# Gate rows loaded by DMA instead of multiplied out on TensorE, and gated activations kept in PSUM, in a fused transformer stack

### What is the reference?

```python
aff = jax.nn.softmax(x @ Wr + br, axis=-1)
vals, idx = jax.lax.top_k(aff, K)
gates = jnp.sum(jax.nn.one_hot(idx, E, dtype=x.dtype) * vals[..., None], axis=-2)
...
def step(acc, p):
    W1, B1, W2, B2, g = p
    h = _gelu(x @ W1 + B1)
    return (acc + g[..., None] * (h @ W2 + B2), None)
```

### What does the change do?

The table of gates is turned on TensorE to a row per expert, evicted, and saved to DRAM (`save_gates`). From the fourth entry of each layer on (`BY_PE = 3`, both halves `LOADED`) the row of a gate is not spread by a matmul: a DMA reads it back, broadcast to all partitions, into one of four slots in `qst`, issued when the entry four earlier has its gated hidden values. The product with the gate, which stood in SBUF (`hid`), is written into the PSUM bank where the spread gate stood; ScalarE's and VectorE's splitting read it there. Plain experts use four such banks (4 to 7) and four slots of `act_out`, gated ones two banks. Waits change with it: TensorE's up product of a plain unit waits for ScalarE (`act`) instead of VectorE (`hid`), and a refill of the ring waits for the weights' splitting (`wdown`) instead of the down product (`y`). Some semaphores now run across layers.

```diff
-        act_out, hid = pT[:, 0:2, :], pT[:, 2:4, :]
+        act_out, hid = pT[:, 0:4, :], pT[:, 2:4, :]
...
+        gate_rows = pT[:, 7, 0:S]
+        gate_slot = [qst[:, k, :].bitcast(f32) for k in range(RING)]
+        gd = [nc.dram_tensor(f"gates{L}", (EP, N), f32, kind="Internal").ap() for L in range(4)]
...
+        BY_PE = 3
+        LOADED = {True: (0, 1), False: (0, 1)}
+        loads = [[2 * len(range(BY_PE + (k - BY_PE) % RING, ROUTE[L]["ENT"], RING)) if L < 2 else
+                  len(range(BY_PE + (k - BY_PE) % RING, ROUTE[L]["ENT"], RING)) for k in range(RING)] for L in range(4)]
+        loads_before = [[sum(loads[M][k] for M in range(L)) for k in range(RING)] for L in range(4)]
...
+        def rows_loaded(L, k, before):
+
+            return 16 * loads_before[L][k] + (32 if L < 2 else 16) * before
+
+        def gate_bank(glu, kept):
+
+            return 6 + kept % 2 if glu else 4 + kept
...
+                halves = LOADED[L < 2]
+                cut = slice(halves[0] * HALF, N)
+
+                def load_gates(e, k):
+                    if L < 2:
+                        for side in range(2):
+                            sp.dma_start(gate_slot[k][64 * side:64 * side + 64, cut],
+                                         gd[L][bass.ds(2 * e + side, 1), cut].broadcast_to([64, N - cut.start])).then_inc(gate_in[k], 16)
+                    else:
+                        sp.dma_start(gate_slot[k][:, cut],
+                                     gd[L][bass.ds(e, 1), cut].broadcast_to([P, N - cut.start])).then_inc(gate_in[k], 16)
+
+                def save_gates():
+                    sp.wait_ge(rows_out, L + 1)
+                    for j in range(4):
+                        sp.dma_start(gd[L].rearrange("e (a j n) -> j e a n", a=NHALF, j=4)[j],
+                                     gate_rows[EP * j:EP * (j + 1), :].rearrange("e (a n) -> e a n", a=NHALF)).then_inc(rows_saved, 16)
+
+                def first_gates():
+                    sp.wait_ge(rows_saved, 64 * (L + 1))
+                    for e in range(BY_PE, RING):
+                        load_gates(e, e)
+
...
+                    save_gates()
+                    save_keys(2)
                     shift_windows()
+                    for K in (1, 3):
+                        sp.wait_ge(k_saved[K], 48)
+                    first_gates()
...
+                if L > 0:
+                    save_gates()
+                    first_gates()
+
+                def refill(e, behind, k):
+                    sp.wait_ge(M["wdown"], behind + 1)
+                    if L > 1:
+                        sp.wait_ge(M["act"], 2 * behind + 2)
+                    sp.dma_start(ring[:, k, 0:cols], w[e, :, :]).then_inc(ring_in[k], 16)
+                    sp.wait_ge(M["hid"], 2 * behind + 2 + UP_AHEAD)
+                    load_gates(e, k)
+
                 with sp.Fori(0, n // RING - 1) as i:
                     for k in range(RING):
-                        sp.wait_ge(M["y"], 2 * RING * i + 2 * (k + 1) + UP_AHEAD)
-                        sp.dma_start(ring[:, k, 0:cols], w[RING * i + RING + k, :, :]).then_inc(ring_in[k], 16)
+                        refill(RING * i + RING + k, RING * i + k, k)
                 for e in range(n - n % RING, n):
-                    sp.wait_ge(M["y"], 2 * (e - RING) + 2 + UP_AHEAD)
-                    sp.dma_start(ring[:, e % RING, 0:cols], w[e, :, :]).then_inc(ring_in[e % RING], 16)
+                    refill(e, e - RING, e % RING)
...
+            def turn_rows(L):
+                pe.wait_ge(rt["tab"], L + 1)
+                for hf in range(NHALF):
+                    pe.transpose(PS[:, 1, S + hf * P:S + (hf + 1) * P],
+                                 wtab[:, 4 * hf:4 * hf + 4, :].rearrange("p t e -> p (t e)"), ident)
...
-                def up(unit, entry, slot, hf):
+                def up(unit, entry, slot, hf, first=False):
 
                     if hf == 0:
                         pe.wait_ge(M["wup"], entry + 1)
-                    pe.wait_ge(M["gated"] if glu else M["hid"], unit + 1)
+                    if glu:
+                        pe.wait_ge(M["gated"], unit + 1)
+                    elif first:
+                        pe.wait_ge(M["hid"], unit + 1)
+                    else:
+                        pe.wait_ge(M["act"], unit - 1)
                     c = slice(hf * HALF, (hf + 1) * HALF)
                     mm = product(PS[:, 2 + hf, :], slot % 2, slice(0, P), xhi[:, c], xlo[:, c], True)
                     if glu:
                         mm = product(PS[:, 4 + hf, :], slot % 2, slice(P, 2 * P), xhi[:, c], xlo[:, c], True)
                     mm.then_inc(M["up"], 1)
 
-                def spread(unit, entry, hf):
-
-                    pe.wait_ge(M["hid"], unit + 1)
+                def spread(unit, entry, kept, first=False):
+
+                    hf = kept % 2
+                    if first:
+                        pe.wait_ge(M["hid"], kept % 2 + 1)
+                    else:
+                        pe.wait_ge(M["lo"], unit - (1 if glu else 3))
                     if glu:
                         w = pick64[:, bass.ds(entry * P, P)]
                     else:
                         w = pick[:, bass.ds(entry, 1)].broadcast_to([PARTS * EP, P])
-                    pe.matmul(PS[:, 6 + hf, :], w, wT[:, hf * HALF:(hf + 1) * HALF],
+                    pe.matmul(PS[:, gate_bank(glu, kept), :], w, wT[:, hf * HALF:(hf + 1) * HALF],
                               start=True, stop=True).then_inc(M["spread"], 1)
...
+                turn_rows(L)
                 turn_weights(L)
+                pe.wait_ge(rt["wT"], 2 * (L + 1))
                 for hf in range(NHALF):
+                    if hf == 1:
+                        pe.wait_ge(rows_out, L + 1)
...
-                    spread(u + 2, u // 2 + 1, u % 2)
+                    if u // 2 + 1 < BY_PE or u % 2 not in LOADED[glu]:
+                        spread(u + 2, u // 2 + 1, (u + 2) % KEPT, first=(u + 2 < (2 if glu else 4)))
...
-                            spread(u + 2, RING * i + k + 1, hf)
+                            if hf not in LOADED[glu]:
+                                spread(u + 2, RING * i + k + 1, (2 * k + hf + 2) % KEPT)
...
+                act.activation(gate_rows, PS[:, 1, S:2 * S], ACT.Copy).then_inc(rows_out, 1)
...
-                def unit(u, slot, hf):
+                def unit(u, slot, kept, first=False):
+                    hf = kept % 2
                     act.wait_ge(M["up"], u + 1)
-                    act.wait_ge(M["gated"] if glu else M["hid"], u + 1)
+                    if glu:
+                        act.wait_ge(M["gated"], u + 1)
+                    elif not first:
+                        act.wait_ge(M["hid"], u - 1)
                     bias = 0.0 if glu else ring[:, slot, 2 * P:2 * P + 1]
-                    act.activation(act_out[:, hf, :], PS[:, 2 + hf, :], func, bias=bias).then_inc(M["act"], 1)
+                    act.activation(act_out[:, hf if glu else kept, :], PS[:, 2 + hf, :], func, bias=bias).then_inc(M["act"], 1)
 
                 def first_part(u, kept, first=False):
-                    hf = kept % 2
                     act.wait_ge(M["hid"], u + 1 + UP_AHEAD)
                     if not first:
                         act.wait_ge(M["y"], u + 1 + UP_AHEAD - KEPT)
-                    act.activation(hid_hi[:, kept, :], hid[:, hf, :], ACT.Copy).then_inc(M["hi"], 1)
+                    act.activation(hid_hi[:, kept, :], PS[:, gate_bank(glu, kept), :], ACT.Copy).then_inc(M["hi"], 1)
...
-                def unit(u, kept, hf_first=False, first=False):
+                by_dma = LOADED[glu]
+
+                def spreads(e, hf):
+
+                    return 2 * BY_PE + (e - BY_PE) + 1 if len(by_dma) == 1 and not (isinstance(e, int) and e < BY_PE) else 2 * e + hf + 1
+
+                def unit(u, e, kept, gate):
                     hf = kept % 2
+                    started = isinstance(u, int)
+                    o = PS[:, gate_bank(glu, kept), :]
                     dve.wait_ge(M["act"], u + 1)
-                    if not hf_first:
-                        dve.wait_ge(M["lo"], u - 1)
-                    src = act_out
                     if glu:
-                        dve.tensor_tensor(hid[:, hf, :], act_out[:, hf, :], PS[:, 4 + hf, :],
-                                          ALU.mult).then_inc(M["gated"], 1)
-                        src = hid
-                        if not first:
+                        src = hid[:, hf, :] if gate is None else o
+                        if not (started and u < 2):
+                            dve.wait_ge(M["lo"], u - 1)
+                        dve.tensor_tensor(src, act_out[:, hf, :], PS[:, 4 + hf, :], ALU.mult).then_inc(M["gated"], 1)
+                        if not (started and u == 0):
                             second_part(u - 1, (kept - 1) % KEPT)
                         dve.wait_ge(M["gated"], u + 1 + UP_AHEAD)
```

(86 more changed lines are left out.)

### What did one profiled run look like?

The page is one execution under the profiler, slowest core; times in us unless marked ns, Lnnn a source line. Parts: engine busy times, 40 slices in busy tenths (PEclk is TensorE's granted clock), DMA queues, the critical chain, the costliest instruction groups (busy, mean ns, idle before and its releaser), DMA issues.

```text
span 679.7 us, 11675 instructions
## 1 busy us (share of the span) xinstructions
PE 622.9 (92%) x3531; PEld 437.2 (64%) x3555; DVE 506.3 (74%) x1287; ACT 368.4 (54%) x635; POOL 229.9 (34%) x438
## 2 busy tenths in 40 slices
PE   9898999888999799988997899999987999969996
PEld 6684777556776467745665467777665777645774
DVE  6868988879773488878535798888769888457886
ACT  6346554435667255425662477777642665624774
POOL 3212466331103026621121166766620000202672
PEclk9989999989999989999999899999998999998999
DMA  8254111010000001110002011111000000000111
GB/s 275 74 156 132 48 47 35 19 41 3 27 3 4 24 0 47 36 32 2 5 5 69 1 40 40 39 39 46 22 26 3 6 24 3 2 1 6 43 39 40
DMA packets 22446, 25.51 MB, mean 38 GB/s; under 512 B 4930, under 2 KB 19938, under 8 KB 22396
## 3 DMA queue, kind: packets, MB, share of 16 engines
q1 hardware_dynamic: 21820, 23.87, 12.0%
q10 hardware_dynamic: 576, 1.02, 0.4%
HBM read 20.58 MB, written 3.77 MB: 36 GB/s over the span
## 4 chain that ended last, share of the span: by engine, by line
PE 76%; DVE 14%; ACT 4%; issue 3%; DMA 1%; POOL 1%; DVEq 0%; SPq 0%; ACTq 0%
PE PS L673 13%; PE PS L675 12%; PE PS L674 12%; PE PS L695 5%; PE PS L905 5%; PE PS L813 4%; PE PS L516 4%; PE PS L888 4%; DVE negmax L1581 2%; PE PS L920 2%; DVE qst L1541 2%; DVE consts L1587 2%; PE PS L885 1%; PE PS L861 1%; ACT pT L1186 1%
## 5 line engine op out<-in xcount | busy, mean ns | idle before, releaser
L419 POOL TENSOR_TENSOR wpair<-ring,ones_col 128x128 fp32r<-128x128 f32 (+1 forms) x150 | 79.7, 531 | 160.2 <-PE PS L675 113.9
L1486 DVE TENSOR_TENSOR pT<-pT,PS 128x512 f32<-128x512 f32 x150 | 102.5, 684 | 28.7 <-ACT pT L1087 23.2
L1186 ACT ACTIVATE pT<-PS 128x512 f32<-128x512 f32 x160 | 92.0, 592 | 50.2 <-PE PS L888 40.9
L1492 DVE TENSOR_TENSOR hid_lo<-pT,hid_hi 128x512 fp32r<-128x512 f32 x150 | 108.5, 723 | 2.9 <-ACT hid_hi L1094 1.6
L1094 ACT ACTIVATE hid_hi<-pT 128x512 fp32r<-128x512 f32 x150 | 93.8, 625 | 22.7 <-DVE pT L1486 22.3
L421 POOL TENSOR_TENSOR wpair<-ring,wpair 128x128 fp32r<-128x128 f32 (+1 forms) x150 | 100.9, 673 | 11.7
L673 PE MATMUL PS<-hid_hi,wpair 128*128 128x512 f32 x150 | 85.9, 573 | 4.4 <-DVE hid_lo L1492 4.4
L673 PE MATMUL PS<-xhi,wpair 128*128 128x512 f32 x204 | 84.7, 415 | 2.1 <-DVE pT L1486 1.4
L1087 ACT ACTIVATE pT<-PS,ring 128x512 f32<-128x512 f32 x96 | 65.8, 688 | 36.7 <-PE PS L675 36.7
L675 PE MATMUL PS<-xhi,wpair 128*128 128x512 f32 x204 | 82.5, 404 | 0.0
L674 PE MATMUL PS<-xlo,wpair 128*128 128x512 f32 x204 | 82.3, 404 | 0.0
(11 more groups left out here) (233 smaller groups left out, 1129.1 us busy)
## 6 DMA issues: line engine op xcount, KB each, us to landing
ring<-in_mlp SPq DMA_DIRECT2D x48, 128.5 KB, 2.0
ring<-in_glu SPq DMA_DIRECT2D x27, 192.0 KB, 2.4
kz<-keys SPq DMA_DIRECT2D x36, 96.0 KB
keys<-qst SPq DMA_DIRECT2D x6, 512.0 KB, 3.6
qst<-kfull SPq DMA_DIRECT2D x96, 4.0 KB
wq<-in_wq SPq DMA_DIRECT2D x3, 256.0 KB, 3.6
x_res<-in_x SPq DMA_DIRECT2D x1, 512.0 KB, 4.8
ctx_tok<-in_ctx_tok SPq DMA_DIRECT2D x1, 512.0 KB, 6.2
```

What stands on the lines that cost most here:

```text
L419: pool.tensor_tensor(wpair[:, pair, 0, c], w, ones, ALU.mult).then_inc(M["wstep"], 1)
L1186: act.activation(pT[:, w % 8, :], PS[:, 2 + w % 2, :], ACT.Exp, scale=sc).then_inc(A["p"], 1)
L1486: dve.tensor_tensor(hid[:, hf, :], src[:, hf, :], PS[:, 6 + hf, :], ALU.mult).then_inc(M["hid"], 1)
L1492: dve.tensor_tensor(hid_lo[:, kept, :], hid[:, kept % 2, :], hid_hi[:, kept, :].bitcast(f32), ALU.subtract).then_inc(M["lo"], 1)
```

### How fast was the old version?

| | before |
|---|---|
| time, median of 3 (us) | 683.15 (681.99 to 683.82) |
| profiled execution, its own time / span (us) | 681.47 / 679.7 |
| PE busy | 622.9 us (92%) |
| DVE / ACT / POOL busy | 506.3 / 368.4 / 229.9 us |
| chain that ended last, by engine | PE 76%, DVE 14%, ACT 4% |
| chain, by line | L673 13%, L675 12%, L674 12%, L695 5% |
| chain within 385 to 493 us (experts of layer 2) | L673 27.3%, L675 26.6%, L674 26.2%, L695 13.4% |
| spread matmul L695 | 96 plain + 54 gated, median record 391 ns |
| DVE L1486 (gate product) | x150, mean 684 ns |
| ACT L1186, L1094, L1087 (plain) | mean 592, 625, 688 ns |
| loads `ring<-in_mlp` / `ring<-in_glu` | 128.5 KB in 2.0 us / 192.0 KB in 2.4 us |
| granted TensorE clock, mean | 0.975 |

### What did the forecast say?

The prediction took TensorE to set the pace in the expert loops, a plain unit every 1.63 us and a gated one every 2.30. Sum: 683.2 - 29 (removed matmuls) + 4 (added costs) = 658 us, range 651 to 671.

### Faster or slower?

Run time went down by 2.7%.

The changed kernel takes 664.84 us (median of 4, 663.48 to 666.34) against 683.26 us (median of 4) for the kernel before: ratio 0.9733, 95% interval 0.9707 to 0.9759, 18.4 us less. The profiled execution took 666.34 us (span 664.5), that of the kernel before 681.47 us (span 679.7), so the two traces differ by 15.2 us only, and what follows splits up those 15.2.

The account below looks back on a forecast made before the run.

Parts of the forecast that it names:

- The removed matmuls: Expert loops on TensorE: 126 spread matmuls (84 plain, 42 gated) go, about 0.23 us each, 29 us gained.
- The costs of the change: Per layer transposes, an eviction and TensorE's wait (0.5 us), 63 loads and a round trip: together 4 us given back.
- The round trip of the rows: Through memory before each layer's fourth entry: six units (8 to 12 us) should mostly cover it.
- Gated units with extra VectorE work: VectorE's three operations of 0.68 to 0.72 us come close to 2.07 us; a few gated units may gain less.
- DMA as the real risk: Plain entries load 512 + 128.5 KB every 2.8 us, 230 GB/s; against about 290 GB/s this should just fit.
- slower case: Broadcast loads land only every 4.8 us: plain entries cost 4.8 instead of 3.26 us, about 752 us; slower 0.07.
- Putting the product into PSUM: Takes an SBUF read out of VectorE's subtraction (0.723 us); counted as nothing.

### Why was the prediction right, and which of its terms were wrong?

The kernel went from 683.26 to 664.84 us. The main cause is that TensorE sets the pace in the expert loops and lost 126 matmuls there. With one spare matmul of the same kind put back into each of those 126 units, the kernel took 692.24 us instead of 664.84. With the gated product in PSUM and the new waits kept, but every gate spread on TensorE, it took 686.9, where the kernel before, timed beside it, took 682.45. So the whole gain comes from the spreads; the other half of the change costs a little.

- **The removed matmuls, forecast at 29 us (126 at 0.23 us).** Right in kind, too small. A unit became 0.26 us shorter in every layer (2.30 to 2.04 and 1.62 to 1.36), which is 33 us. Dividing a unit's time by its number of matmuls gave the spread an even share; the nine or six matmuls that are left pace at 0.227 us, the spread cost the rest. The profile had the sign: with a spread in front, the first matmul of a down product had a record of 573 ns on the average, against 395 for the others. The spare spread moved that long record to the up product.
- **The costs of the change (start of each layer, loads, round trip), "together I give back 4 us".** This is the step that failed: in the traces the stages gave back 17 us (32.8 less 16.0), 4.1 at the layers' starts, 7.6 in a stall of layer 0, 1.9 in other units of layer 0 and 3.4 in the later layers. The start of a stage, first up to first down product, got 4.1 us longer over four layers, against 2 forecast. It holds the waits for the evicted rows, and a new chain: the next spread must wait until VectorE has subtracted from the same bank. The chain in layer 1 after the change shows it:

```profile
256.15 0.61 ACT hid_hi L1176
256.79 0.70 DVE hid_lo L1590
257.53 0.39 PE PS L765
```

- **The round trip of the rows, forecast as covered by the first six units.** It put these units at 8 to 12 us; they keep their spreads, and at 1.63 and 2.30 us they are 10 to 14 us. The gates came nearly in time (in layer 0 VectorE waited for them once, for 1.1 us), but the forecast asked only when the gates land, not what stands behind them on SyncE. Layer 0's refill of the weight ring for the fifth entry, on the same queue, went out at 75.0 us instead of 67.5, behind the saving (2.6 us of issues), the first load (1.2) and twelve issues for the next layer's keys (6.4) that the change had also put behind a long wait. It landed 5.2 us later, and TensorE stood for 5.0 us and then ran at the low clock for a while: 7.6 us. With nothing but two refills sent ahead of the saving, the kernel took 658.7 us, and the wait fell to 0.4 us; a wait of VectorE of 1.4 us for the first loaded gates then showed in the units. With the refill as late but the loads cut to a sixteenth, 3.7 us of the wait remained.
- **Gated units with extra VectorE work, forecast to gain less.** So it was: while layer 0 prepares masks on VectorE, units take 2.28, 2.30 and 2.46 us, where 2.04 is the rule. Those, the last three gaps of the layer and its first one cost 1.9 us. The Trainium skill (VectorE: DVE Perf Modes, the section on the TRN2 errata) gives a float32 `tensor_tensor` addition of N columns as (N + 151) / 0.96 ns, 691 ns for 512; the subtraction measures 682 ns here. Back to back, the three operations of a gated unit start 0.60 us apart (their records overlap), 1.80 us in all, so a gated unit of 2.04 us leaves 0.24 us for further VectorE work.
- **DMA as the real risk, forecast to just fit.** It fitted. From 400 to 478 us the queue moved 222 GB/s at 0.69 of the engines' time. The units were as short as with loads of a sixteenth of the size. Loads of 512 KB land in 4.8 us, the pace on which the forecast built its slower case (752 us), but they overlap, so the landing time of one is not the spacing of many.
- **Putting the product into PSUM, counted as nothing.** The subtraction fell from 723 to 682 ns and the gate product of plain units rose from 684 to 757, and with every spread kept the kernel gained nothing.

The rest is 3.4 us in layers 1 to 3. About half of it lies in layer 2, in the six units between the third and the ninth down product: they lost their spreads and take 10.4 us as before (up to 2.29 us each). VectorE adds the residual in each of the first eight units of a layer (L1552). Its three operations of such a unit take 1.58 us, one behind the other without idle time, more than the 1.36 that TensorE needs:

```profile
394.80 0.69 DVE L1584 TENSOR_TENSOR PS<-pT,PS 128x512 f32<-128x512 f32 x1
395.40 0.68 DVE L1590 TENSOR_TENSOR hid_lo<-PS,hid_hi 128x512 fp32r<-128x512 f32 x1
396.00 0.34 DVE L1552 SCALAR_TENSOR_TENSOR x_res<-xn,gtan,x_res 128x128 f32<-128x128 f32 x1
396.38 0.70 DVE L1584 TENSOR_TENSOR PS<-pT,PS 128x512 f32<-128x512 f32 x1
```

That VectorE sets the pace of these units is read from the trace; no run moves the additions away. The forecast of 658 us erred by two terms that partly cancel: 4 us too little gained and, in the traces, 13 too much lost.

### What carries over to other kernels?

When work moves from a busy engine to DMA, read the queue of the engine that issues it as a program of its own: every issue put into it, and every wait moved ahead, delays everything behind it, and the delay shows on another engine, under another tile's name. Here one save that moved ahead held back twelve issues from 38 to 59 us, and the new save and first load took 3.8 us more. Then send first what is needed first; here two early requests brought another 6 us. To price one of a row of matmuls, look at what its neighbour's record does beside it, or remove it; the even share was about a tenth too low. And the freed engine brings the others up close: after 0.26 us per unit, VectorE's three operations take 1.80 of the 2.04 us of a gated unit, and where it has a fourth one the spread's removal gains less or nothing.

### What did the runs show of the hardware?

The kind of VectorE's operands changes GpSimd's time. GpSimd's splitting on 128x128 from 400 to 470 us (plain experts), min/median/max in ns, in the kernel before, in the kernel after, and with no loads:

```profile
L421 POOL TENSOR_TENSOR wpair<-ring,wpair x43: 460/789/987, 399.8 to 468.1; 128x128 fp32r<-128x128 f32 x43
L419 POOL TENSOR_TENSOR wpair<-ring,ones_col x43: 392/403/875, 401.4 to 469.7; 128x128 fp32r<-128x128 f32 x43
```

```profile
L477 POOL TENSOR_TENSOR wpair<-ring,wpair x51: 457/788/836, 399.9 to 469.9; 128x128 fp32r<-128x128 f32 x51
L475 POOL TENSOR_TENSOR wpair<-ring,ones_col x50: 393/404/956, 400.7 to 469.4; 128x128 fp32r<-128x128 f32 x50
```

```profile
L465 POOL TENSOR_TENSOR wpair<-ring,ones_col x44: 398/402/408, 400.0 to 468.7; 128x128 fp32r<-128x128 f32 x44
L467 POOL TENSOR_TENSOR wpair<-ring,wpair x44: 457/460/466, 400.4 to 469.2; 128x128 fp32r<-128x128 f32 x44
```

Before, VectorE's subtraction read two SBUF tiles. After, the gate product of plain units does (activation and loaded row), and it takes 757 ns on the average instead of 684. With no loads every VectorE operation of the loop has an operand in PSUM; then no GpSimd record is stretched, and the product takes 692 ns. With the loads cut to a sixteenth the product kept 746 ns and GpSimd's longest record 956 ns, so it is the operands and not the traffic. The Trainium skill (GPSIMD Engine Reference, Specifications) says that GpSimd's SBUF interfaces are shared with VectorE, with contention where a VectorE instruction has two SBUF inputs; these traces agree. In this kernel the stretched records cost little: the 52 steady units of layer 2 took 71.4 us, where 52 of 1.36 are 70.7.

An idle gap of 5.0 us costs TensorE more than itself. Behind it matmuls came 0.42 to 0.43 us apart instead of 0.23, at a granted clock of 0.53 from 82 to 87 us, and the down products around it lost 7.6 us. With the loads cut to a sixteenth the gap was 3.7 us, the granted clock 0.50 in the 3 us behind it, and the down products lost 5.3 us there.
